# The opening of a two-layer attention and mixture-of-experts kernel reordered: tokens fetched first, weights split on arrival, statistics of the second batch and the zero fill moved back

## The diff under test

- The first token group is issued by ScalarE ahead of its weights; `wo` goes from ScalarE's queue to SyncE's, and the gate weights ahead of the zero fill.
- The four copies of the context values (`cv`) are issued by SyncE, not by ScalarE inside its tile 3; the zero fill is issued behind them.
- ScalarE loads its function table with a one-element activation at once, and splits the weights before it scales the first tokens. VectorE takes the low part of `wkvx` ahead of the normalization, and that of `wqkv` before the context is scaled.
- The matmuls of the context's projection stand behind those of tile 0, and with them its squares, sums and reciprocal roots.
- VectorE's normalization of group 1 moves into tile 0. Statistics and reciprocal roots of groups 2 and 3 move into tiles 1 and 3.

```diff
--- before.py
+++ after.py
@@ -42,6 +42,8 @@
 
 RT_PADDED, RT_SHIFTED, RT_PICKED, RT_SLOTS, RT_STEPS = 1, 3, 18, 55, 68
 R1_TABLES, R1_GATES, R1_FLAGS, R1_CHOSEN = 16, 18, 60, 62
+
+STATISTICS = {1: 2, 3: 3}
 UNITS = H * BT
 PAIRS = UNITS // 2
 QT = S // P // 2
@@ -484,7 +486,6 @@
             def load_tokens(g):
                 sp.dma_start(x[:, g * GT:(g + 1) * GT, :], x_tiled[:, g * GT:(g + 1) * GT, :]).then_inc(s[f"x_in{g}"], 16)
 
-            load_tokens(0)
             sp.dma_start(xc[:], ap["ctx"]).then_inc(s["consts"], 16)
             sp.dma_start(lnx_g[:], ap["lnx_g"]).then_inc(s["consts"], 16)
             sp.dma_start(lnx_b[:], ap["lnx_b"]).then_inc(s["consts"], 16)
@@ -495,15 +496,22 @@
             load_tokens(1)
             load_tokens(2)
             load_tokens(3)
+            sp.dma_start(wo[:], ap["wo0"]).then_inc(s["wo_in"], 16)
             sp.dma_start(bo[:], ap["bo0"].partition_broadcast(P)).then_inc(s["wo_in"], 16)
+            sp.dma_start(gate_w[:], ap["gate0"]).then_inc(s["gw_in"], 16)
+            sp.dma_start(gate1_w[:], ap["gate1"]).then_inc(s["gw_in"], 16)
+
+
+            sp.wait_ge(s["c_dve"], 8)
+            for bb in range(B):
+                for half in range(2):
+                    sp.dma_start(cv[half * C:(half + 1) * C, bb].bitcast(F32), v[bb * C:(bb + 1) * C, KT - 1].bitcast(F32)).then_inc(s["ctx_in"], 16)
 
             sp.wait_ge(s["zero_s"], 1)
             for part in (rows[0:ROUTED * P], results[0:ROUTED * P]):
                 sp.dma_start(part.rearrange("(n p) d -> p n d", p=P),
                              zeros[:].unsqueeze(1).broadcast_to((P, ROUTED, D))).then_inc(s["zeroed"], 16)
 
-            sp.dma_start(gate_w[:], ap["gate0"]).then_inc(s["gw_in"], 16)
-            sp.dma_start(gate1_w[:], ap["gate1"]).then_inc(s["gw_in"], 16)
             sp.wait_ge(s["qkv_s"], B * BT)
             sp.dma_start(w_raw[:, 0:FGU], ap["experts0"][0][:, 0:FGU]).then_inc(s["shared_in"], 16)
             attention_done(sp)
@@ -561,11 +569,6 @@
             pool.memset(first_row[0:1], 1.0).then_inc(s["cst"], 1)
             pool.memset(tail[:], 0.0).then_inc(s["cst"], 1)
 
-            pool.wait_ge(s["c_dve"], 2)
-            pool.tensor_scalar(crs[:], cmv[:, 1:2], LN_EPS, None, ALU.add).then_inc(s["c_pool"], 1)
-            pool.wait_ge(s["c_pool"], 1)
-            pool.tensor_tensor(crs[:], crs[:], neg_half[:, 0:1], ALU.pow).then_inc(s["c_pool"], 1)
-
             def inverse_group(n, g, slope, shift):
 
                 r = rstd[:, g * GT:(g + 1) * GT]
@@ -600,16 +603,18 @@
                 pool.wait_ge(s["rms0"], n + 1)
                 pool.tensor_tensor(rms[:, n % GT, :], rms[:, n % GT, :], neg_half[:, 0:2 * H], ALU.pow).then_inc(s["rms_s"], 1)
 
-            for g in range(2):
+            def inverse0(g):
+
                 inverse_group(0, g, 1.0 + LN_EPS, LN_EPS * LN_EPS)
+
+            inverse0(0)
+            pool.wait_ge(s["c_dve"], 2)
+            pool.tensor_scalar(crs[:], cmv[:, 1:2], LN_EPS, None, ALU.add).then_inc(s["c_pool"], 1)
+            pool.wait_ge(s["c_pool"], 1)
+            pool.tensor_tensor(crs[:], crs[:], neg_half[:, 0:1], ALU.pow).then_inc(s["c_pool"], 1)
             low_tokens(0)
             low_tokens(1)
-            for g in range(2, GROUPS):
-                inverse_group(0, g, 1.0 + LN_EPS, LN_EPS * LN_EPS)
-            pool.wait_ge(s["c_dve"], 6)
-            pool.tensor_scalar(cms[:], cms[:], 1.0 / HD, RMS_EPS ** 2, ALU.mult, ALU.max).then_inc(s["c_pool"], 1)
-            pool.wait_ge(s["c_pool"], 3)
-            pool.tensor_tensor(cms[:], cms[:], neg_half[:, 0:H], ALU.pow).then_inc(s["c_pool"], 1)
+            inverse0(1)
 
             for b in range(B):
                 if b:
@@ -620,6 +625,13 @@
                     reciprocal_rms(n)
                     if j + 2 < BT:
                         low_tokens(n + 2)
+                    if n == 0:
+                        pool.wait_ge(s["c_dve"], 6)
+                        pool.tensor_scalar(cms[:], cms[:], 1.0 / HD, RMS_EPS ** 2, ALU.mult, ALU.max).then_inc(s["c_pool"], 1)
+                        pool.wait_ge(s["c_pool"], 3)
+                        pool.tensor_tensor(cms[:], cms[:], neg_half[:, 0:H], ALU.pow).then_inc(s["c_pool"], 1)
+                    if n in STATISTICS:
+                        inverse0(STATISTICS[n])
                     if n == 2:
                         pool.wait_ge(s["wsp_h"], 3)
                         pool.tensor_tensor(wo_l[:], wo[:], wo_h[:].bitcast(F32), ALU.subtract).then_inc(s["wsp_l"], 1)
@@ -789,9 +801,9 @@
             def copy(o, i, name, n=1):
                 act.activation(o, i, ACT.Copy).then_inc(s[name], n)
 
+            act.dma_start(x[:, 0:GT, :], x_tiled[:, 0:GT, :]).then_inc(s["x_in0"], 16)
             act.dma_start(wkvx[:], ap["wkvx"]).then_inc(s["ctx_in"], 16)
             act.dma_start(wqkv[:], ap["wqkv"]).then_inc(s["wq_in"], 16)
-            act.dma_start(wo[:], ap["wo0"]).then_inc(s["wo_in"], 16)
 
             def tokens_scaled(n):
 
@@ -832,20 +844,25 @@
                 cols = slice(n % BT * P, (n % BT + 1) * P)
                 act.activation(kT[:, :, 0, cols], heads(7), ACT.Identity, bias=zeros[:, 0:1], scale=k_gain[:]).then_inc(s["kh_s"], 1)
 
+            act.wait_ge(s["zero_s"], 1)
+            act.activation(shift[:, 0:1], zeros[:, 0:1], ACT.Identity, bias=zeros[:, 0:1], scale=zeros[:, 0:1])
+            act.wait_ge(s["ctx_in"], 16)
+            copy(wkvx_h[:], wkvx[:], "wsp_h")
+            act.wait_ge(s["wq_in"], 16)
+            copy(wqkv_h[:], wqkv[:], "wsp_h")
             act.wait_ge(s["consts"], 7 * 16)
             tokens_scaled(0)
-            act.wait_ge(s["ctx_in"], 16)
-            copy(wkvx_h[:], wkvx[:], "wsp_h")
             tokens_high(0)
-            act.wait_ge(s["wq_in"], 16)
-            copy(wqkv_h[:], wqkv[:], "wsp_h")
+            tokens_scaled(1)
+            tokens_high(1)
             act.wait_ge(s["c_dve"], 5)
             copy(ch[:], cf[:], "c_act")
-            tokens_scaled(1)
-            tokens_high(1)
-            act.wait_ge(s["c_pe"], 2)
-            act.activation(csq[:], psum[:, 7, 0:D], ACT.Square).then_inc(s["c_act"], 1)
-            copy(v[:, KT - 1, :, 0:HD], psum[:, 7, D:].rearrange("p (h d) -> p h d", h=H), "c_act")
+
+            def context_squares():
+
+                act.wait_ge(s["c_pe"], 2)
+                act.activation(csq[:], psum[:, 7, 0:D], ACT.Square).then_inc(s["c_act"], 1)
+                copy(v[:, KT - 1, :, 0:HD], psum[:, 7, D:].rearrange("p (h d) -> p h d", h=H), "c_act")
 
             for b in range(B):
                 if b:
@@ -860,6 +877,8 @@
                     values_high(n)
                     if j + 2 < BT:
                         tokens_high(n + 2)
+                    if n == 0:
+                        context_squares()
                     if n == 1:
                         act.wait_ge(s["wo_in"], 32)
                         copy(wo_h[:], wo[:], "wsp_h")
@@ -867,12 +886,6 @@
                         act.wait_ge(s["c_pe"], 3)
                         act.activation(kT[:, :, 0, CTX0:], heads(6), ACT.Identity, bias=zeros[:, 0:1],
                                        scale=k_gain[:]).then_inc(s["c_act"], 1)
-                    if n == 3:
-
-                        act.wait_ge(s["c_dve"], 8)
-                        for bb in range(B):
-                            for half in range(2):
-                                act.dma_start(cv[half * C:(half + 1) * C, bb].bitcast(F32), v[bb * C:(bb + 1) * C, KT - 1].bitcast(F32)).then_inc(s["ctx_in"], 16)
                     if j >= 2:
                         queries_high(n - 2)
                         keys_high(n - 2)
@@ -1283,43 +1296,42 @@
             dve.bn_stats(cstat[:], xc[:]).then_inc(s["c_dve"], 1)
             dve.wait_ge(s["c_dve"], 1)
             dve.bn_aggr(cmv[:], cstat[:]).then_inc(s["c_dve"], 1)
+            dve.wait_ge(s["wsp_h"], 1)
+            dve.tensor_tensor(wkvx_l[:], wkvx[:], wkvx_h[:].bitcast(F32), ALU.subtract).then_inc(s["mask_s"], 1)
             normalized(0, 0, x)
             dve.wait_ge(s["c_pool"], 2)
             dve.tensor_scalar(xcn[:], xc[:], cmv[:, 0:1], crs[:], ALU.subtract, ALU.mult).then_inc(s["c_dve"], 1)
             dve.scalar_tensor_tensor(out=k_gain[:], in0=qk_col[:, 0:1], scalar=HD ** -0.5, in1=qk_col[:, 1:2],
                                      op0=ALU.mult, op1=ALU.mult).then_inc(s["gain_s"], 1)
-            dve.wait_ge(s["x_in1"], 16)
-            statistics(0, 1, x)
+            dve.wait_ge(s["wsp_h"], 2)
+            dve.tensor_tensor(wqkv_l[:], wqkv[:], wqkv_h[:].bitcast(F32), ALU.subtract).then_inc(s["wqk_l"], 1)
             dve.wait_ge(s["c_pe"], 1)
             for k in range(KX):
                 dve.tensor_scalar(cf[:, k, :], psum[0:PX, 6, k * P:(k + 1) * P], lnx_g[:, k:k + 1], lnx_b[:, k:k + 1],
                                   ALU.mult, ALU.add).then_inc(s["c_dve"], 1)
-            dve.wait_ge(s["wsp_h"], 1)
```

(33 more changed lines are left out.)

## The program it belongs to

```python
def layernorm(x, g, b):
    mu = jnp.mean(x, axis=-1, keepdims=True)
    var = jnp.mean((x - mu) ** 2, axis=-1, keepdims=True)
    return (x - mu) * jax.lax.rsqrt(var + LN_EPS) * g + b
...
    xn = layernorm(x, ln_x_g, ln_x_b)            # the context
    ln = layernorm(latents, ln_l_g, ln_l_b)      # the tokens
    q = ln @ Wq.T
    kv = jnp.concatenate([xn @ Wkv.T, ln @ Wlkv.T], axis=1)
    k, v = (kv[..., :INNER], kv[..., INNER:])
    qn = rmsnorm(q, qn_g) * SCALE
    kn = rmsnorm(k, kn_g)
    attn = jnp.einsum('bhid,bhjd->bhij', qn, kn)
    attn = jnp.where(full_mask[:, None, None, :], attn, -jnp.finfo(attn.dtype).max)
    attn = jax.nn.softmax(attn, axis=-1)
    out = jnp.einsum('bhij,bhjd->bhid', attn, v)
    return out @ Wo.T + bo
...
x = x + _L0_xattn_ref(ctx_768, _layernorm(x, axis=-1), mask_BxS2_bk0, ...)
x = x + _L0_ffn_ref(_layernorm(x, axis=-1), ...)     # 8 experts, top 2, and a shared one
x = x + _L1_xattn_ref(_layernorm(x, axis=-1), ctx_768, ...)
x = x + _L1_ffn_ref(_layernorm(x, axis=-1), ...)     # 8 experts that choose their tokens
```

## The kernel as it stood

| what | value |
|---|---|
| time, median of 3 | 1134.38 us (1131.78 to 1135.12) |
| the profiled execution's own time | 1138.09 us |
| its span | 1136.5 us |
| PE / DVE / ACT / POOL busy | 85% / 65% / 49% / 38% |
| share of the chain of waits: PE, DVE, ACT, POOL, DMA | 71%, 12%, 5%, 5%, 2% |
| tokens of the first group landed | 9.7 us |
| first projection matmuls on the chain | 26.5 us |
| first matmul of the attention | 76.6 us |
| PE busy in 52:78 us | 16.84 of 26 us |
| DMA share in 0:15, 15:26, 26:40, 40:52, 52:78 us | 0.84, 1.09, 1.08, 0.90, 0.00 |
| granted PE clock in the same stretches | 1.00, 1.00, 0.99, 0.78, 0.76 |

### Its profile

One profiled execution on the slowest core, in us unless ns is written; L12 is line 12 of the kernel. 1 busy time (PEld: TensorE's weight loads), 2 busy tenths in 40 slices (PEclk: granted clock), 3 DMA queues, 4 the chain that ended last, 5 costly groups with the idle time before them and its releaser, 6 DMA issues.

```text
span 1136.5 us, 19541 instructions
## 1 busy us (share of the span) xinstructions
PE 970.7 (85%) x6718; PEld 896.1 (79%) x6719; DVE 739.1 (65%) x1690; ACT 558.1 (49%) x1260; POOL 428.5 (38%) x437
## 2 busy tenths in 40 slices
PE   2769999779999799999999999995783169999993
PEld 1658999658899789999999999994662158898993
DVE  5578888387988756644434433346897758877770
ACT  2538778356777653324444444432793043444530
POOL 3640111260532401763303333317754027444632
PEclk9879999898999999999999999998797579999997
DMA  9800000010000040231323323113118014454421
GB/s 331 275 1 1 2 1 1 1 52 1 1 1 2 1 146 10 103 120 32 122 107 115 115 78 133 61 56 96 42 53 281 19 39 126 117 169 130 120 30 18
DMA packets 44823, 88.33 MB, mean 78 GB/s; under 512 B 7122, under 2 KB 37906, under 8 KB 42450
## 3 DMA queue, kind: packets, MB, share of 16 engines
q0 software_dynamic: 10896, 36.84, 11.5%
q1 hardware_dynamic: 27666, 43.38, 11.2%
q10 hardware_dynamic: 6192, 7.21, 1.9%
HBM read 56.68 MB, written 30.21 MB: 76 GB/s over the span
## 4 chain that ended last, share of the span: by engine, by line
PE 71%; DVE 12%; ACT 5%; POOL 5%; issue 3%; DMA 2%; ACTq 0%; DVEq 0%; POOLq 0%; SPq 0%
PE psum L1970 40%; PE psum L2235 9%; PE psum L2486 7%; PE psum L2094 4%; PE psum L2221 3%; POOL rms L601 2%; DVE reached L1849 2%; PE psum L2075 1%; DVE dup L1253 1%; DVE hot L1900 1%; DMA xb<-expert_rows 1%; PE psum L2112 1%; ACT p L1115 1%; DVE pT_l L1382 1%; DVE neg_main L1374 1%
## 5 line engine op out<-in xcount | busy, mean ns | idle before, releaser
L1613 DVE TENSOR_TENSOR hT_l<-psum,hT_h 128x384 fp32r<-128x384 f32 x108 | 53.1, 491 | 122.8 <-ACT hT_h L790 122.1
L633 POOL TENSOR_TENSOR oT_l<-oT,oT_h 128x256 fp32r<-128x256 f32 x32 | 23.4, 731 | 213.0 <-ACT oT_h L790 213.0
L1970 PE MATMUL psum<-w_h,xbT_h 128*128 128x320 f32 (+1 forms) x304 | 101.1, 333 | 1.0 <-issue 0.9
L1970 PE MATMUL psum<-w_l,xbT_h 128*128 128x320 f32 (+1 forms) x304 | 98.2, 323 | 0.0
L1970 PE MATMUL psum<-w_h,xbT_l 128*128 128x320 f32 (+1 forms) x304 | 98.1, 323 | 0.0
L2235 PE MATMUL psum<-w_h,hT_h 128*128 128x256 f32 x324 | 94.1, 290 | 1.6 <-DVE hT_l L1613 1.6
L2235 PE MATMUL psum<-w_l,hT_h 128*128 128x256 f32 x324 | 91.8, 283 | 0.0
L781 POOL DMA_INDIRECT y<-ye,tokens x32 | 57.5, 1798 | 87.0 <-DVE ye L1959 79.7
L1382 DVE TENSOR_TENSOR pT_l<-psum,pT_h 128x512 fp32r<-128x512 f32 x128 | 84.3, 679 | 5.9 <-ACT pT_h L790 5.8
L665 POOL TENSOR_TENSOR w_l<-w_raw,w_h 128x4352 fp32r<-128x4352 f32 x8 | 77.3, 9661 | 24.7 <-ACT w_h L790 24.6
L790 ACT ACTIVATE pT_h<-psum 128x512 fp32r<-128x512 f32 x128 | 69.7, 602 | 27.5 <-PE psum L2094 27.3
(11 more groups left out here) (410 smaller groups left out, 3202.1 us busy)
## 6 DMA issues: line engine op xcount, KB each, us to landing
w_raw<-in_experts POOLq DMA_DIRECT2D x8, 2176.0 KB, 8.9
v_raw<-in_experts SPq DMA_DIRECT2D x8, 2048.0 KB, 8.4
expert_rows<-zeros SPq DMA_DIRECT2D x1, 6144.0 KB, 22.7
expert_results<-zeros SPq DMA_DIRECT2D x1, 6144.0 KB, 40.5
xb<-expert_rows SPq DMA_DIRECT2D x39, 128.0 KB, 2.0
expert_results<-y_sb ACTq DMA_DIRECT2D x38, 128.0 KB, 1.7
x<-in_x SPq DMA_DIRECT2D x4, 512.0 KB, 8.2
token_rows<-xn SPq DMA_DIRECT2D x4, 512.0 KB, 3.3
```

Source lines behind the costliest of these rows:

```text
L1613: dve.tensor_tensor(hT_l[:, 3 * c:3 * c + whole, :], psum[:, 5 + c, 0:whole * P].rearrange("p (k c) -> p k c", k=whole), hT_h[:, 3 * c:3 * ...
L1970: last = pe.matmul(o, l, r, start=n == 0, stop=n == len(pairs) - 1)
```

## Forecast, written ahead of the run

The prediction took a chain of short waits, not an engine, to bound the kernel where the change acts. 12.5 + 4.25 - 3, nearly 14 us gained, gave 1120.5 us, with a range of 1114 to 1129 us.

## On the chip

Faster: a run takes 0.82% less time than it did.

The kernel after the change took 1124.93 us (median of 10, 1121.23 to 1130.51) against 1133.95 us (median of 10) before: a ratio of 0.9918, 95% interval 0.9898 to 0.9938. A later set of the same two kernels gave 1122.56 us (6 runs) against 1135.38 us (11 runs), 0.9888 with 0.9863 to 0.9914. The gain is 9.0 us in one set and 12.8 us in the other, and the two intervals overlap: 9 to 13 us, 0.8 to 1.1%. The profiled execution of after took 1121.87 us, near the lowest of its set; that of before, 1138.09 us, lay above its set's median by 4. The 16 us between the two profiles are therefore not the gain.

What follows compares the result with a forecast made beforehand.

Steps and rivals of the forecast that it cites:

- 12.5 us gained ahead of tile 0: Head: tokens land near 5.5 us, table load and weight splits overlap statistics and normalization; first projection at 14 instead of 26.5 us.
- 4.25 us gained from the copies: Inside the projections: the four context copies leave ScalarE, which the chain shows from 45.27 to 49.52 us; 4.25 us gained.
- 3 us lost in the tiles: Projections: normalization and statistics add some 6 us of VectorE work, about half hidden in waits for GpSimd's roots; 3 us lost.
- its first terms: Start of the head: 512 KB of tokens, first in their queue, take 4 to 5 us and land near 5.5 us.
- The fill beside the attention: Zero fill: needed much later, and no compute was seen slowed while it ran; no loss counted.
- the strongest case against the forecast: Attention start: clock held at 0.75 some 70 us more, about 18 us lost, ending at 1138 us; chance of slower 0.03.
- The reach to the end: Behind the projections: everything depends on them in order, so the gain of nearly 14 us should reach the end.
- the forecast's nearly 14: Whole sum: 12.5 us from the head plus 4.25 from the copies minus 3 in the tiles, nearly 14 us gained.

## Looking back

### Why the prediction was nearly right: two places found, two terms mis-sized

The forecast was 1120.5 us with 1114 to 1129; the changed kernel took 1124.93 us. The direction held and the time lies in the range, but two terms of the sum (12.5 us gained ahead of tile 0, 4.25 us gained from the copies, 3 us lost in the tiles) were mis-sized, the first and the last. All start times here are first matmuls on TensorE, in us from the start:

| kernel | tile 0 | tile 2 | tile 5 | attention |
|---|---|---|---|---|
| before, first trace | 26.17 | 34.77 | 53.01 | 76.58 |
| before, second trace | 25.89 | 33.92 | 50.64 | 73.11 |
| after, first trace | 15.79 | 27.84 | 41.10 | 63.80 |
| after, second trace | 15.95 | 27.69 | 41.60 | 64.27 |
| after, context matmuls ahead of tile 0 | 21.00 | 32.75 | 47.00 | 69.69 |
| after, copies on ScalarE and fill at once | 15.82 | 27.77 | 44.81 | 68.55 |
| after, first tokens fetched by SyncE | 16.39 | 28.45 | 41.72 | 64.39 |
| after, fill ahead of the copies | 16.06 | 27.73 | 41.68 | 64.36 |

**The main cause.** The change starts the attention 9 to 12.5 us earlier (64.0 us, against 73.1 and 76.6 in two traces of before), and the measured 9 to 13 us lie there. Two of its parts carry most of it, each shown by undoing it alone. With the context's six matmuls ahead of tile 0 again the attention started 5.65 us later and the kernel took 1129.07 us; with the four context copies issued by ScalarE again, and the zero fill at once, it started 4.5 us later and the kernel took 1128.02 us. The unchanged after kernel took 1124.93 and 1122.56 us in two sets. Among executions of the same mean clock the two parts are worth some 5 and some 3 us. That the weight splits and the table load, moved to the front, carry the rest is argued from the head below, not shown.

**The head, forecast at 12.5 us.** It was said that the tokens would land near 5.5 us and the first projection start near 14 us. The tokens landed at 5.3 us, as said, but the projection started at 15.8 us: 10.1 us of gain against the second trace of before. The step that failed was to count from the tokens. VectorE had the tokens' statistics early, but then waited 2.90 us for the last of seven constants issued one behind the other by SyncE, which was issued at 4.51 us and landed at 10.03. After that it took the low part of `wkvx`, 1.11 us, ahead of the normalization: the forecast let both weight splits run beside the normalization, but this piece stands on the chain in front of it. With the tokens fetched in the old way they landed 2.6 us later and the attention started 0.35 us later. So the early fetch, on which the forecast put its first terms, brought almost nothing. Of the 10.1 us, 5.2 are the context matmuls (21.0 instead of 15.8 us when they stood ahead again: TensorE waited 3.3 us for the context's low part and then worked 2.9); the other 4.9 are left for the table load and the weight splits moved into the wait for data, which was not tried alone.

**The copies, forecast at 4.25 us.** The place was right, and the size as far as it can be told: 4.5 us later in one trace, some 3 us by the times at equal clock. That trace had 1.4 us of slower matmuls in tile 5 (5.36 us from tile 5 to tile 6, against 4.02 and 3.98), so 4.5 us is rather its upper end. ScalarE works its program in order and ran no activation while it issued the copies: with the fill under way the four took 5.05 us, of which 4.0 us stood idle in front of the next activation. Whether the copies would have held it without the fill was not tried. The forecast read this off the chain of waits of before, where the hold stood between two pieces of the chain.

The Trainium skill, "DMA: Bandwidth & Descriptors", section "Issuing engines are not separate DMA queues", says that issuing from several engines saves only the sequencer's time, usually small beside the transfer. The traces agree that it is the sequencer's time that counts, but with a big transfer under way it was not small here: the same four copies of 128 KB took 2.47 us to issue ahead of the fill, about 5 us on ScalarE's own queue beside it (7.5 us from issue to landing in the median), and 22.02 us behind it on SyncE's.

**The work moved into the tiles, forecast at 3 us lost.** This term was too low. From tile 0 to the attention before took 47.2 us (second trace) and after 48.0 us. The copies alone should have shortened it by 3 to 4.5, so some 4 to 5 us were given back (48.0 + 4.5 - 47.2 is 5.3, with 3 it is 3.8). Most of it is to be seen between tile 0 and tile 2: 12.05 us after, 8.03 before, 4.0 us more. The chain lays this to order rather than to VectorE's added busy time, by which the forecast priced it. The roots of the context (1.3 us on GpSimd) now stand behind the roots and the low part of tile 0, the scaled copy of the context's keys (`cdup`) behind them, and TensorE waited 3.14 us for it where it had waited 0.34. With the context's matmuls done earlier, ahead of tile 0, it waited even longer, 4.52 us, so it is not their result that comes late. The six context matmuls themselves add 1.4 us between tile 0 and tile 1: the forecast took their 2.93 us off the head and put nothing for them in the tiles. Some slower matmuls in tile 0 came on top, and a wait of 1.25 us ahead of tile 2 fell away. The forecast hid half of the work in waits; here the chain went straight through it. The order within tile 0 alone was not put back in any run.

**The fill beside the attention.** It was said that compute isn't slowed by it, and the strongest case against the forecast was a low clock held by it. With the fill put back ahead of the copies, so that it landed near 50 us and not near 68, the kernel took 1124.88 us and the attention started at 64.36 us, the same. The fill stands beside the first 4 us of the attention only. The low-clock stretch where the attention starts was 13.7 us long in the first trace of before and in the first of after, 20.5 and 17.1 us in the second ones, and 17.1 us with the fill put back: not longer for the fill.

**The reach to the end.** It was said that what is gained ahead of the attention is gained at the end. In eight traces the span behind the start of the attention is 1022 us and 0.29 us for each us at the lower clock, within 1.3 us (a line fitted to the eight rows), whatever the head did:

| kernel | behind the start of the attention, us | of it at 1.2 GHz, us |
|---|---|---|
| after, first tokens fetched by SyncE | 1055.9 | 117.2 |
| after, first trace | 1056.2 | 117.6 |
| before, first trace | 1059.9 | 124.7 |
| after, second trace | 1059.9 | 128.0 |
| before, second trace | 1061.8 | 133.3 |
| after, context matmuls ahead of tile 0 | 1061.1 | 136.0 |
| after, fill ahead of the copies | 1063.0 | 141.4 |
| after, copies on ScalarE and fill at once | 1064.3 | 142.7 |

So nothing that can be told from the clock was lost or won behind by the change, and the spread of 8 to 9 us within one kernel is in good part how long the lower clock was granted. Whether the kernel after is granted it for less time in the mean is not settled: its mean clock was 0.937 and 0.941 in two sets, that of before 0.935 to 0.936 in three.

**The base of the sum.** Against the first trace of before the attention starts 12.8 us earlier, against the forecast's nearly 14, and yet the first set of times gave 9.0 us. A second trace of before, with the attention at 73.11 instead of 76.58 us, explains most of it: the profiled execution used for the forecast was slow in the very stretch that the change touches. Two traces don't tell which head is the usual one; the 9 to 10 us that remain between the two kernels at equal clock are nearer to the second.

### What to carry to other kernels

In a head made of many short waits, look for what an in-order engine is held by: a transfer issued by a compute engine while a large one is under way, or matmuls whose input comes late and which stand ahead of matmuls that are ready. Price work moved into a pipelined loop by where it stands in each engine's program relative to what another engine waits for, not by its busy time alone, and price it on the engine that it moves on as well: six matmuls taken off the head are still worked in the loop. Where seven small transfers share one semaphore with what the first step needs, fetching the big tile earlier can bring nothing, as it brought 0.35 us here. And before a difference of a few microseconds is read from one trace, see how far that trace's own time lies from the median.

### What the runs showed of the hardware that was not expected

The same program, with the same waits, had its attention start at 73.1 and at 76.6 us. In the slow trace matmuls of 512 columns took 0.63 us or more for all of tile 5 and part of tile 3; in the other one 0.39 to 0.40 us from the fourth matmul of tile 5 on. The granted clock in 37 to 60 us was 0.78 and 0.93. In both, TensorE had been idle for 3.4 to 3.5 us ahead of the transposes in front of tile 5. The first matmuls after the start are slow in every trace: in the changed kernel the first projection takes 3.72 us from its first to its last matmul and the next one 2.07. The granted clock is given as 1.00 for 15 to 26 us of the kernel before, where the context's matmuls of 512 columns took 0.63 us, so that figure alone does not tell at what speed the first matmuls run.

The Trainium skill, "TensorE: Matmul & The Clock Gate", section "What's actually happening", says that the slow state is the default and that activity releases it, and that the same kernel shows another number of slow matmuls from run to run. The traces agree: idle time stood ahead of each slow stretch named here, and how long the stretch lasted differed between two executions of one program. The attention started 3.5 us apart in them, of which 0.3 us stood at tile 0 already.
